# Windowed-attention scores computed head by head, on tiles of 64 rows by 32 columns of the array

## The chip, the core and the metric

One Trainium2 chip, one of its cores. The metric is the device time of one execution in microseconds (us). TensorE (PE) runs matmuls and, beside them, weight loads (PEld); VectorE (DVE), ScalarE (ACT) and GpSimd (POOL) do the elementwise work; SyncE (SP) starts DMAs.

## The reference, cut to what matters

The input is 2048 tokens of 128 channels. A causal attention with 16 heads of 8 channels comes first. Then come six layers of windowed attention with 16 heads of 64 channels, each followed by a gated feed-forward part (FFN). This is one layer's attention; the change lies in its scores, all six times:

```
qkv = x @ Wqkv                                  # 128 -> 3 * 1024
q, k = l2norm(q) * qs, l2norm(k) * ksc          # then rotary tables
sim = einsum('bhwie,bhwje->bhwij', bq, bk2) * 8 # 32 queries of a window, 64 keys: its own window and the one before
attn = softmax(where(mask, -max, sim))
out = einsum('bhwij,bhwje->bhwie', attn, bv2) @ Wo
```

A window has 32 tokens. Everything is float32; only the mask is added as a bfloat16 matmul with an identity.

## The kernel before, in words

The first attention ends at about 500 us. The layers then run as one software pipeline over tiles of 128 tokens (4 windows): 16 tiles a layer, 96 in all. In one slot of the pipeline each engine works on up to five tiles at different stages, in an order written out by hand in its function `chunk`; semaphores carry the dependences. `live` says which stages are on in a slot, `n` counts tiles. Four slots make a chunk; the FFN of 512 tokens is spread over the four slots of a chunk.

TensorE's slot is: `values(n-4)` (probabilities times v), `project(n, 0)` (q), `turn_qk(n-2, 0)` (eight transposes of q into `tb`), `project_out(n-4)`, `turn_qk(n-2, 1)` (k), `project(n, 1)` (k), `turn_probs(n-3)`, `scores(n-2)`, `project(n-2, 2)` (v); FFN matmuls stand between them. The projections share one buffer, `pj`, and both turns share `tb`: `turn_qk(.., 1)` waits on `turn_taken[0]` until ScalarE's `take_q` has emptied it.

The 16 heads are 8 pairs. A transposed q tile has the two heads of a pair in partitions 0 to 63 and 64 to 127. `take_q` (L1381) copies it in two instructions of 64 partitions into `qbd`, a layout that was zeroed once on GpSimd (L1184): head 0's queries beside 32 columns of zeros, and zeros beside head 1's, so that one matmul over all 128 partitions gives the scores of both heads. `scores` (L1519) first puts the mask into both banks of `sb_` (L1523), then issues 32 matmuls of 128 rows by 64 columns of the array with 64 moving columns. The trace has 64 for each tile: a float32 matmul is two passes there, each with its weight load.

ScalarE's slot is: `shift_tile`, `take_v`, `exps`, `take_o`, `copy_qk(n, 0)`, `take_q`, `square_qk(n, 0)`, `take_k`, `square_qk(n, 1)`, `copy_qk(n, 1)`, `take_pt` (L1408, the probabilities' transposes into `ptbd`), `halo`. VectorE's slot has normalisations, rotary products, sums, the softmax (`soft_in`, `denominators`, `soft_out`) and the residual sums.

## Time and profile before

| | |
|---|---|
| runs, median (lowest to highest) | 2200.58 us (2197.61 to 2202.32), 3 runs |
| the profiled execution, its own time | 2197.67 us |
| its span, first to last instruction | 2195.8 us |
| busy: PE, DVE, ACT, POOL | 96%, 89%, 80%, 52% of the span |
| mean granted TensorE clock | 0.985 of full |

The shares are over the whole span. The first attention, up to about 500 us, has other limits than the layers, so the layers are read from windows of their own. An engine's "idle before" says what ended its idle time.

### The profile page before, as it was taken

Reading aid. Unit: us, or ns where it says so; the run is one execution under the profiler, and the core shown is the slowest. Engines: PE = TensorE matmul, PEld = TensorE weight load, DVE = VectorE, ACT = ScalarE, POOL = GpSimd, SP = SyncE. Lnnn points to the kernel's source line nnn. Section 1 sums busy time; section 2 is a strip of 40 time slices with the busy share of each in tenths; the row PEclk is TensorE's granted clock in tenths of the full one; section 3 lists DMA queues with packets and bytes.
Section 4 is the critical chain, followed back from the end, with each engine's and each line's share of the span. In section 5 each row is a group of like instructions: output and inputs, shape, how many; then the busy total and the mean of one; then the engine's idle time right before and its main releaser. Section 6 shows DMA issues by size and latency. Waiting matters only on the chain. (4 is left out here: it accounts for less than half of the span.)

```text
span 2195.8 us, 54297 instructions
## 1 busy us (share of the span) xinstructions
PE 2109.6 (96%) x21396; PEld 1306.9 (60%) x21396; DVE 1943.7 (89%) x2648; ACT 1763.6 (80%) x2142; POOL 1152.2 (52%) x507
## 2 busy tenths in 40 slices
PE   7999999995999999999999999999999999999996
PEld 3333333323666666666666666666676666666663
DVE  7899999535999999999999999999999999999984
ACT  2455656784889999899998899988999989998873
POOL 2100000005767666676676676666766667666650
PEclk8999999998999999999999999999999999999998
DMA  5011200000111111111111111111111111111111
GB/s 149 25 34 34 82 6 7 2 1 25 40 40 38 51 46 34 44 37 49 50 37 43 30 49 56 34 40 30 58 50 37 34 34 55 49 40 32 40 31 29
DMA packets 54961, 87.98 MB, mean 40 GB/s; under 512 B 16373, under 2 KB 37683, under 8 KB 54707
## 3 DMA queue, kind: packets, MB, share of 16 engines
q1 hardware_dynamic: 54707, 84.46, 13.8%
q8 instruction: 176, 2.88, 0.5%
q14 instruction: 78, 0.64, 0.1%
HBM read 29.51 MB, written 4.19 MB: 15 GB/s over the span
## 5 line engine op out<-in xcount | busy, mean ns | idle before, releaser
L1056 POOL TENSOR_TENSOR prod_s<-qk_n,tab 128x1024 f32<-128x1024 f32 x192 | 450.4, 2367 | 506.7 <-DVE qk_n L1212 506.7
L1506 PE MATMUL pj<-wqkv_sb,xs 128*128 128x512 f32 x1152 | 568.2, 616 | 9.8 <-ACT xs L1361 4.7
L1151 POOL TENSOR_TENSOR rnorm<-ssum,minus_half 128x32 f32<-128x32 f32 x96 | 521.2, 5430 | 9.2 <-issue 7.5
L705 ACT ACTIVATE probs<-st 128x1024 f32<-128x1024 f32 (+3 forms) x320 | 273.7, 894 | 170.4 <-PE st L792 89.7
L625 DVE TENSOR_REDUCE mpart<-sc 128x1 f32<-128x512 f32 (+3 forms) x560 | 337.4, 668 | 32.3 <-PE sc L770 16.1
L1506 PEld LDWEIGHTS pj<-wqkv_sb,xs 128*128 128x128 f32 x1152 | 196.9, 191 | 169.6 <-issue 156.5
L1219 DVE TENSOR_TENSOR prod_c<-qk_n,tab 128x1024 f32<-128x1024 f32 x192 | 234.6, 1222 | 4.0 <-POOL tab L1144 0.7
L1226 DVE TENSOR_TENSOR prod_c<-prod_c,prod_s 128x1024 f32<-128x1024 f32 x192 | 234.8, 1223 | 3.3
L1200 DVE TENSOR_REDUCE ssum<-squares 128x16 f32<-128x1024 f32 x192 | 224.7, 1211 | 4.0 <-ACT squares L1372 4.0
L1515 PEld LDWEIGHTS tb<-ident,prod_c 128*128 128x128 f32 x1536 | 176.1, 141 | 84.7 <-issue 84.5
L1372 ACT ACTIVATE squares<-pj 128x1024 f32<-128x1024 f32 x192 | 196.7, 1024 | 28.2 <-PE pj L1506 25.9
L1534 PEld LDWEIGHTS sb<-kt,qbd 128*64 128x64 f32 x6144 | 192.6, 138 | 41.1 <-issue 41.1
L1515 PE MATMUL tb<-ident,prod_c 128*128 128x128 f32 x1536 | 199.9, 273 | 16.6 <-ACT qbd L1386 16.6
L1534 PE MATMUL sb<-kt,qbd 128*64 128x64 f32 x6144 | 205.9, 225 | 0.0
L770 PE MATMUL sc<-k_rows,q_rows 72*128 72x512 bf16 (+3 forms) x640 | 196.7, 361 | 4.6 <-DVE mpart L625 3.5
L1386 ACT ACTIVATE qbd<-tb 64x1024 f32<-64x1024 f32 x192 | 194.6, 1013 | 7.0 <-PE tb L1515 5.9
L1560 PEld LDWEIGHTS ub<-ptbd,v_odd 128*64 128x64 f32 x3072 | 155.7, 138 | 74.5 <-issue 71.5
L1413 ACT ACTIVATE ptbd<-ub 64x1024 f32<-64x1024 f32 x192 | 195.1, 1016 | 3.0 <-PE ub L1545 1.9
L578 POOL CAST nm<-negm 16x128 bf16<-16x128 f32 x16 | 4.5, 280 | 365.3 <-ACT negm L684 365.3
L1560 PE MATMUL ub<-ptbd,v_odd 128*64 128x64 f32 x3072 | 189.3, 225 | 2.1 <-ACT ptbd L1413 1.3
L1568 PE MATMUL ub<-ot,wo_sb 128*128 128x128 f32 x1536 | 187.2, 275 | 2.5 <-ACT ot L1420 2.5
L1568 PEld LDWEIGHTS ub<-ot,wo_sb 128*128 128x128 f32 x1536 | 180.8, 192 | 13.7 <-issue 13.7
(159 smaller groups left out, 3782.2 us busy)
## 6 DMA issues: line engine op xcount, KB each, us to landing
v_odd<-v_even SPq DMA_DIRECT2D x96, 384.0 KB, 3.5
v_odd<-v_even SPq DMA_DIRECT2D x96, 128.0 KB, 3.4
wqkv_sb<-in_L_ffn_Wqkv_dram SPq DMA_DIRECT2D x18, 512.0 KB, 3.7
q_rows<-q_parts SPq DMA_DIRECT2D x48, 96.0 KB
k_rows<-k_parts SPq DMA_DIRECT2D x9, 384.0 KB
wo_sb<-in_L_ffn_Wo_dram SPq DMA_DIRECT2D x6, 512.0 KB, 4.1
rot<-const_rot_dram SPq DMA_DIRECT2D x1, 2048.0 KB, 11.5
w_sb<-in_L_ffn_W_dram SPq DMA_DIRECT2D x6, 341.0 KB
```

The costliest lines, as they stand in the source:

```text
L625: v.tensor_reduce(mpart[b % 2][:, 4 * hh[0] + ii:4 * hh[-1] + ii + 1:4, kc], sc_bank[unit_slot[k] % SC][:, 0:len(hh) * n].rearrange("p (h ...
L705: a.activation(probs[n % 2][:, 2 * r:2 * r + 2, off:BANK], st_bank[r][:, :, off:BANK], ACT.Exp, scale=float(DK) ** -0.5).then_inc(exp_done ...
L1056: eng.tensor_tensor(dst[:, :, ::-1, :], src, table.broadcast_to([P, HEADS, 2, DIM_HEAD // 2]), ALU.mult).then_inc(sin_done[p], 1)
L1151: g.tensor_tensor(rnorm[:].rearrange("p k h -> p (k h)"), ssum[:].rearrange("p k h -> p (k h)"), minus_half[:, 0:2 * HEADS], ALU.pow).then ...
L1200: v.tensor_reduce(ssum[:, p, :], squares[p][:], AX.X, ALU.add).then_inc(summed[p], 1)
L1219: v.tensor_tensor(prod_c[p][:], qk_n[p][:], tab[s][:, 2 * p, :].unsqueeze(1).broadcast_to([P, HEADS, DIM_HEAD]), ALU.mult).then_inc(cos_do ...
L1226: v.tensor_tensor(prod_c[p][:], prod_c[p][:], prod_s[p][:], ALU.add).then_inc(added[p], 1)
L1506: last = pe.matmul(pj[:, r * BANK:(r + 1) * BANK], xs[s][:], wqkv_sb[:, cols], start=True, stop=True)
L1515: last = pe.transpose(tb[:, a * P:(a + 1) * P], prod_c[p][:].rearrange("p h d -> p (h d)")[:, a * P:(a + 1) * P], ident[:])
L1534: last = pe.matmul(sb_[64 * g:64 * g + 64, col:col + 2 * WINDOW], qbd[:, pair, win, :, :].rearrange("p h q -> p (h q)"), kt[s][:, pair, wi ...
L1560: last = pe.matmul(dst, vals[:, col:col + DIM_HEAD], ptbd[:, pair, g, :, h * WINDOW:(h + 1) * WINDOW], start=True, stop=True, skip_group_c ...
L1568: last = pe.matmul(ub[:, 0:P], wo_sb[:, pair, :], ot[:, pair, :], start=(pair == 0), stop=(pair == PAIRS - 1))
```

## The change

Queries are kept as they come out of the transposes, in `qt`, with one copy of 128 partitions and no zero blocks. Each head of each window has its own matmul: 64 rows of the array (the head's 64 channels) by 32 columns (its 32 queries), with the same 64 moving columns. Rows 0 to 63 (first head of a pair) write to the first bank of `sb_`, rows 64 to 127 to the second. The column groups 0 to 3 are the window's parity and the pair's parity. There are 64 matmuls a tile in place of 32, so 128 passes in place of 64. `ptbd` is indexed anew for the new order of the probabilities; its copies and the `values` matmuls keep their number and size. The second mask matmul now stands behind the waits for q, k and the halo.

```
-        qbd = outer_sb("qbd", [P, PAIRS, NW, 2, WINDOW])
-        ptbd = outer_sb("ptbd", [P, PAIRS, 2, 2, 2 * WINDOW])
+        qt = outer_sb("qt", [P, PAIRS, P])
+        ptbd = outer_sb("ptbd", [P, PAIRS, 2 * 2, 2, WINDOW])
...
-                    g.memset(qbd[:], 0.0).then_inc(inits, 1)
...
-                        for h in range(2):
-                            rows = slice(h * half, (h + 1) * half)
-                            last = a.activation(qbd[rows, :, :, h, :],
-                                                tb[rows, :].rearrange("p (a w q) -> p a w q", a=PAIRS, w=NW), ACT.Copy)
-                        last.then_inc(turn_taken[0], 1)
+                        a.activation(qt[:], tb[:].rearrange("p (a t) -> p a t", a=PAIRS), ACT.Copy).then_inc(turn_taken[0], 1)
...
                         for r in range(2):
+                            if r == 1:
+                                for p in range(2):
+                                    pe.wait_ge(turn_taken[p], done(n))
+                                pe.wait_ge(halo_made, done(n))
                             pe.matmul(sb_[:, r * BANK:(r + 1) * BANK], ident_bf[:],
...
-                        for pair in range(PAIRS):
-                            for g in range(2):
-                                for w in range(2):
-                                    win = 2 * w + g
-                                    col = (2 * pair + w) * 2 * WINDOW
-                                    last = pe.matmul(sb_[64 * g:64 * g + 64, col:col + 2 * WINDOW],
-                                                     qbd[:, pair, win, :, :].rearrange("p h q -> p (h q)"),
-                                                     kt[s][:, pair, win * WINDOW:win * WINDOW + 2 * WINDOW],
-                                                     start=False, stop=True, skip_group_check=True)
+                        for a in range(PAIRS // 2):
+                            for w in range(2):
+                                for g in range(2):
+                                    for e in range(2):
+                                        win, pair, row = 2 * w + g, 2 * a + e, (2 * g + e) * WINDOW
+                                        for h in range(2):
+                                            dims = slice(64 * h, 64 * h + 64)
+                                            col = h * BANK + (2 * a + w) * 2 * WINDOW
+                                            last = pe.matmul(sb_[row:row + WINDOW, col:col + 2 * WINDOW],
+                                                             qt[dims, pair, win * WINDOW:(win + 1) * WINDOW],
+                                                             kt[s][dims, pair, win * WINDOW:win * WINDOW + 2 * WINDOW],
+                                                             start=False, stop=True, skip_group_check=True)
```

TensorE's order at the scores of one tile, before the change; `wturn_taken0` and `wturn_taken1` say that q and k have been copied, `halo_made` that the keys of the previous window are there:

```order
L1545 MATMUL ub<-ident,wprobs 128x128 [waits z_made,pv_taken,prob_made]
L1545 MATMUL ub<-ident,wprobs 128x128 x7
L1523 MATMUL sb<-wmask,ident_bf 128x512 [waits sc_taken]
L1523 MATMUL sb<-wmask,ident_bf 128x512
L1534 MATMUL sb<-kt,qbd 64x64 [waits halo_made,wturn_taken1,wturn_taken0]
L1534 MATMUL sb<-kt,qbd 64x64 x31
L1506 MATMUL pj<-wqkv_sb,xs 128x512 [waits v_made,squared1,copied1]
```

The same place in the changed kernel, where the mask is L1522 and the projection L1501:

```order
L1545 MATMUL ub<-ident,wprobs 128x128 [waits z_made,pv_taken,prob_made]
L1545 MATMUL ub<-ident,wprobs 128x128 x7
L1522 MATMUL sb<-wmask,ident_bf 128x512 [waits sc_taken]
L1522 MATMUL sb<-wmask,ident_bf 128x512 [waits halo_made,wturn_taken1,wturn_taken0]
L1534 MATMUL sb<-kt,qt 32x64 x64
L1501 MATMUL pj<-wqkv_sb,xs 128x512 [waits v_made,squared1,copied1]
```

The three waits moved up by one matmul, and 32 score matmuls became 64 of half the columns; nothing else moved on TensorE.

ScalarE's order around `take_q` in one slot, before the change:

```order
L1420 ACTIVATE ot<-ub 128x1024 [waits wo_full,pv_full]
L1366 ACTIVATE yrow<-pj 128x1024 [waits normed0,wproj_full0]
L1386 ACTIVATE qbd<-tb 64x32x32 [waits wsc_full,wturn_full0]
L1386 ACTIVATE qbd<-tb 64x32x32
L1372 ACTIVATE squares<-pj 128x1024 [waits summed0,wproj_full0]
```

The same place in the changed kernel:

```order
L1415 ACTIVATE ot<-ub 128x1024 [waits wo_full,pv_full]
L1365 ACTIVATE yrow<-pj 128x1024 [waits normed0,wproj_full0]
L1383 ACTIVATE qt<-tb 128x1024 [waits wsc_full,wturn_full0]
L1371 ACTIVATE squares<-pj 128x1024 [waits summed0,wproj_full0]
```

Two instructions became one with the same waits; the order around it is the same.

## Rows read from the trace of the kernel before

**Rows 1.** The page: busy time of each engine, and TensorE's granted clock in tenths.

```profile
PE 2109.6 (96%) x21396; PEld 1306.9 (60%) x21396; DVE 1943.7 (89%) x2648; ACT 1763.6 (80%) x2142; POOL 1152.2 (52%) x507
...
PEclk8999999998999999999999999999999999999998
```

**Rows 2.** Windows: start:end, length, busy us of each engine, PEclk, DMA, GB/s.

```profile
560.00:605.80 45.80, 44.37 (x547) 32.04 (x546) 44.96 (x46) 38.35 (x46) 35.06 (x12) 1.00 0.13 36
606.00:1200.00 594.00, 589.10 (x6664) 410.36 (x6662) 559.32 (x655) 538.53 (x654) 405.86 (x151) 1.00 0.15 42
900.00:2100.00 1200.00, 1189.81 (x13383) 828.25 (x13382) 1126.67 (x1317) 1088.85 (x1315) 814.98 (x303) 1.00 0.15 41
```

**Rows 3.** TensorE's timeline, the mask matmuls that mark four slots: start us, length.

```profile
590.41 0.59 PE L1523 MATMUL sb<-wmask,ident_bf 128*128 128x512 bf16 x2
605.76 0.59 PE L1523 MATMUL sb<-wmask,ident_bf 128*128 128x512 bf16 x2
...
1212.07 0.59 PE L1523 MATMUL sb<-wmask,ident_bf 128*128 128x512 bf16 x2
...
1279.62 0.59 PE L1523 MATMUL sb<-wmask,ident_bf 128*128 128x512 bf16 x2
```

**Rows 4.** Waits between 900 and 2100 us: total us, times, longest.

```profile
DVE hid L1277 <- ACT gate L1446: 27.7, 36, 1.7
...
DVE Z L1251 <- PE ub L1568: 17.6, 17, 1.0
...
PE tb L1515 <- ACT qbd L1386: 8.0, 18, 0.4
```

**Rows 5.** TensorE's timeline around the scores of one tile.

```profile
1228.24 1.04 PE L1545 MATMUL ub<-ident,wprobs 128*128 128x128 f32 x8
1229.11 0.59 PE L1523 MATMUL sb<-wmask,ident_bf 128*128 128x512 bf16 x2
1229.63 2.13 PE L1534 MATMUL sb<-kt,qbd 128*64 128x64 f32 x64
1231.70 1.99 PE L1506 MATMUL pj<-wqkv_sb,xs 128*128 128x512 f32 x4
1233.61 0.34 PE L1560 MATMUL ub<-ptbd,v_odd 128*64 128x64 f32 x4
1233.78 0.29 PE L1560 MATMUL ub<-ptbd,v_even 128*64 128x64 f32 x4
...
1235.41 0.29 PE L1560 MATMUL ub<-ptbd,v_even 128*64 128x64 f32 x4
1235.63 1.98 PE L1506 MATMUL pj<-wqkv_sb,xs 128*128 128x512 f32 x4
```

**Rows 6.** TensorE's timeline, narrow windows: two of 0.03 us, weight loads in between.

```profile
1229.63 0.28 PE L1534 MATMUL sb<-kt,qbd 128*64 128x64 f32 x2
...
61.44 0.12 PEld L810 LDWEIGHTS o<-probs,v_ext 128*9 128x9 f32 x8 [0.27 <-issue]
...
61.44 0.30 PE L810 MATMUL o<-probs,v_ext 128*9 128x128 f32 x4
```

**Rows 7.** Groups by line: count, busy us, mean ns, idle before and its releaser.

```profile
L1534 PE MATMUL sb<-kt,qbd 128*64 128x64 f32 x6144 | 205.9, 225 | 0.0
...
L1386 ACT ACTIVATE qbd<-tb 64x1024 f32<-64x1024 f32 x192 | 194.6, 1013 | 7.0 <-PE tb L1515 5.9
...
L1394 ACT ACTIVATE kt<-tb 128x1024 f32<-128x1024 f32 x96 | 98.6, 1027 | 11.4 <-PE tb L1515 10.9
...
L1184 POOL MEMSET qbd<- 128x2048 f32 x1 | 1.9, 1946 | 0.0
```

**Rows 8.** ScalarE's timeline over the same stretch as rows 5.

```profile
1228.44 1.03 ACT L1372 ACTIVATE squares<-pj 128x1024 f32<-128x1024 f32 x1
...
1230.26 2.04 ACT L1413 ACTIVATE ptbd<-ub 64x1024 f32<-64x1024 f32 x2
...
1233.80 1.02 ACT L1379 ACTIVATE v_even<-pj 128x1024 f32<-128x1024 f32 x1 [0.44 <-PE pj L1506]
```

More of the change, by code:

```diff
@@ L1412, in take_pt @@
                             rows = slice(w * half, (w + 1) * half)
-                            last = a.activation(ptbd[rows, :, :, w, :],
-                                                ub[rows, :].rearrange("p (a g q) -> p a g q", a=PAIRS, g=2), ACT.Copy)
+                            last = a.activation(ptbd[rows, :, :, w, :].rearrange("p a e q -> p (a e) q"),
+                                                ub[rows, :].rearrange("p (e q) -> p e q", q=WINDOW), ACT.Copy)
                         last.then_inc(pt_taken, 1)
@@ L1453, in chunk @@
                             if joins(l, c) and k == 1:
-                                a.wait_ge(inits, 4)
+                                a.wait_ge(inits, 3)
                             if 0 in on:
@@ L1525, in scores @@
                                       start=True, stop=False, skip_group_check=True)
-                        for p in range(2):
-                            pe.wait_ge(turn_taken[p], done(n))
-                        pe.wait_ge(halo_made, done(n))
-                        for pair in range(PAIRS):
-                            for g in range(2):
-                                for w in range(2):
-                                    win = 2 * w + g
-                                    col = (2 * pair + w) * 2 * WINDOW
-                                    last = pe.matmul(sb_[64 * g:64 * g + 64, col:col + 2 * WINDOW],
-                                                     qbd[:, pair, win, :, :].rearrange("p h q -> p (h q)"),
-                                                     kt[s][:, pair, win * WINDOW:win * WINDOW + 2 * WINDOW],
-                                                     start=False, stop=True, skip_group_check=True)
+                        for a in range(PAIRS // 2):
[10 more added lines that the diff above has]
+                                                             start=False, stop=True, skip_group_check=True)
                         last.then_inc(sc_full, 1)
@@ L1560, in values @@
                                     last = pe.matmul(dst, vals[:, col:col + DIM_HEAD],
-                                                     ptbd[:, pair, g, :, h * WINDOW:(h + 1) * WINDOW],
+                                                     ptbd[:, h * (PAIRS // 2) + pair // 2, 2 * g + pair % 2, :, :],
                                                      start=True, stop=True, skip_group_check=True)
```

## The prediction, made before the changed kernel ran

> **What bounds the kernel now.** I read the page first, then windows over the layers, then the waits, then TensorE's timeline at the scores.
>
> The page has PE at 96% of the span and the clock at 9 tenths or more in nearly all slices [rows 1]; there the reader sees which engine to suspect, no more, because the first attention is mixed in. The windows settle it: between 900 and 2100 us PE is busy 1189.81 of 1200 us (99.1%) at a granted clock of 1.00, the upper of its two levels (2.4 GHz), DVE 1126.67 (93.9%), ACT 1088.85, POOL 814.98 [rows 2]. So in the layers PE is the bound and DVE stands close behind. The slots are regular: four of them with an FFN take 1279.62 - 1212.07 = 67.55 us, and one slot without it takes 605.76 - 590.41 = 15.35 us [rows 3]. In those early slots the windows look different: DVE is busy 44.96 of 45.80 us (98.2%) and PE 44.37 (96.9%), so they are already DVE's [rows 2]. The waits agree: PE waits for `take_q` in 18 places, 8.0 us in 1200, and hardly for anything else; DVE waits 17.6 us for PE's output projection and 27.7 us for the FFN's gate, which stands behind PE's matmuls [rows 4].
>
> Per chunk of four slots that makes PE 67.0 us of work, 0.45 of waiting for `take_q` (8.0 × 67.55 / 1200), and DVE 63.4 us of work (1126.67 × 67.55 / 1200).
>
> **The change, part by part.**
>
> The score matmuls. Now they take from 1229.63 to 1231.70, where the projection starts: 2.07 us for 64 passes [rows 5]. What sets that pace is the question on which everything hangs. The `values` matmuls have the same size of pass and also two column groups of the array: 60 passes start between 1233.61 and 1235.41, and 56 of them, from 1233.78 on, in 1.63 us, so 29 ns a pass or 58 ns a pass and column group [rows 5]. Is this 29 ns of issue, whichever group, or 58 ns of streaming in each group with the groups side by side? The narrow windows answer for columns: two score matmuls start within 0.03 us and both run on, and at 61.44 four matmuls, on four column groups, and eight weight loads start within 0.037 us [rows 6]. So starts are not spaced by 29 ns, and twelve instructions can start at 3.1 ns each. The 58 ns is streaming of 64 columns in one group.
>
> After the change there are 128 passes on 4 column groups × 2 row halves, 16 for each of the eight. If the halves stream side by side as column groups do, the stream is 16 × 58 = 0.93 us. Starting 256 instructions at 3.1 ns takes 0.79 us, hidden beside it but not by much. What stands around the stream now, 2.07 - 32 × 0.058 = 0.21 us (filling, draining), I keep, and add 0.03 us for starting eight streams and not two. So 1.17 us for 2.07: 0.90 us less a tile, 3.6 us a chunk. No row shows two row halves at work; the bounds are nothing gained (each column group takes its 32 passes in turn, 1.86 + 0.21 = 2.07 us) and 128 passes at 29 ns, 3.74 + 0.21 us, which is 1.88 us more. I take the side of overlap because the nearest rows, four column groups with different moving data, overlap fully.
>
> A rule speaks against it. The Trainium skill, TensorEngine Tiling (Array Packing), section Instruction Overhead, says that each matmul has some 60 cycles of overhead, so that a tiling factor must not come out of a dimension that is already small. At 2.4 GHz that is 25 ns, and 128 passes would take 3.2 us where I say 0.93. The row with four starts inside 0.037 us speaks against an overhead that adds up over tiles, the steady pace of `values` leaves it open.
>
> `take_q`. Two copies of 64 partitions at 1013 ns become one of 128 partitions; the copy of k has that size and takes 1027 ns [rows 7]. ACT saves 1.0 us a tile. ACT isn't the bound, so what counts is PE's wait for this copy, 0.45 us a chunk: I take all of it away.
>
> The zeroing of `qbd` (1.9 us on POOL, once) [rows 7] goes. ScalarE waits for these initial values only in the second slot of the layers, with a whole slot to cover them: nothing. The waits before the second mask matmul cost nothing while q, k and halo are early: PE's idle time before the score matmuls is 0.0 [rows 7]. If one came late, the 0.2 us of that mask would no longer cover it. The new indices of `ptbd` leave both copies at 64 partitions by 1024 and `values` at 64 passes: nothing.
>
> What is late next. A shorter stretch of scores leaves ScalarE less time. From the end of the k projection (1228.24) PE reaches `values` in 5.37 us and `project(n, 0)` in 7.39 us [rows 5]; both shrink by 0.90, to 4.47 and 6.49. For the first, ScalarE must finish `take_pt`, at 1232.30, which is 4.06 us after that moment; for the second `take_v`, at 1234.82, of which 0.44 us was waiting for PE, so 6.14 us [rows 8]. Margins of 0.4 and 0.35 us stay. Were they used up, each 0.1 us would cost 96 × 0.1 = 10 us.
>
> **The sum.** PE's chunk becomes 67.55 - 3.6 - 0.45 = 63.5 us, and DVE has 63.4 us of work. DVE doesn't reach 100%: where it is the bound it reaches 98.2% [rows 2], which makes 63.4 / 0.982 = 64.6 us. This is the larger, so the bound passes to DVE, and I take 64.6: 2.95 us less a chunk. The 96 tiles have 95 steps from mask to mask: four without FFN, then 88 with it, which are 22 chunks of 67.55 us from 605.76 on, then three at the end. The 22 chunks give 65 us. The four before are DVE's and give nothing. The last three give perhaps 0.9 us each, 2.7. Together 68 us off the profiled execution's 2197.7 us, so 2129.7; the runs' median lies 2.9 us above that execution, and half of that added gives 2131 us.
>
> **The rivals.**
>
> DVE is no limit. If DVE's waits (45 us in 1200 for gate and projection) all go because PE is early, PE's 63.5 us hold: 4.05 × 22 = 89, with the ends 95 us, 2103. Against it: the order on both engines is fixed, and slots differ in what they load on each. This is the low bound.
>
> The row halves overlap only in part. At 1.6 us for the scores PE's chunk is 67.55 - 1.9 - 0.45 = 65.2, 2.35 × 22 + 2 = 54 us: 2145.
>
> The change doesn't do what it says: halves of rows share a column group's path and take turns. Scores stay at 2.07 us, and only `take_q` is left, 0.45 × 22 = 10 us: 2190. For it: no row shows halves at once. Against it: nothing in the trace.
>
> Slower: the pace belongs to the pass and not to the stream, because each start or each change of tile has its cost. Place: the 128 passes at L1534. Price from the rows: 29 ns each, 1.88 us more a tile, less 0.11 for `take_q`, × 96 = 170 us: 2370. It decides from the point where the stretch takes over 2.07 + 0.11 = 2.18 us, so 17 ns a pass with its load. For it: the trace never shows a sustained pace under 29 ns. Against it: the four starts in 0.037 us. With the page's 60 cycles in place of the 29 ns, the same sum would give some 2320 us.
>
> **How the numbers follow.** Overlap with DVE or PE as the next bound 0.63 (of it 0.08 near 2103), overlap in part 0.13, turns 0.10, slower by the pass 0.12, something unseen 0.02. The likeliest gives 2131. From 2102 to 2191 the first three are held, 0.86 less what the edges lose: about 8 in 10. A measurement of this kernel can tell about 0.2% (4.4 us) from no change. All of the first three are faster by more than that, except where turns also eat into the margins of ScalarE: faster 0.82, same 0.05, slower 0.13.
>
> **What would show it.** In TensorE's timeline the score stretch of 64 → 128 passes from its first start to the projection's start: 1.17 us if right, 2.07 with turns, 4 with a pace by the pass. A chunk of 64.6 us between mask rows. Windows with DVE at 98% and PE at about 96 to 98%. No PE wait left for the copy of q. DVE's waits for gate and Z much shorter. Wrong would be: a score stretch over 2.18 us; new PE waits for `ptbd` or `v_even`, which would mean that ScalarE's margins were gone; or PE's granted clock under 1.00 in the layers because of more idle time.

## The result

The changed kernel takes 2167.66 us (median of 4 runs, 2165.48 to 2169.72), the kernel before 2199.1 us (4 runs): the ratio is 0.9855, with a 95% interval from 0.9838 to 0.9873. That is 31 us off. The profiled execution is 2168.69 us where that of before was 2197.67, 29.0 us off; the prediction had 68. The direction was right and the time lies inside the range, but less than half of the gain arrived.

The page of the changed kernel, busy time and TensorE's granted clock, as in [rows 1]:

```profile
PE 2057.4 (95%) x27540; PEld 1246.3 (58%) x27540; DVE 1941.1 (90%) x2648; ACT 1661.6 (77%) x2046; POOL 1146.1 (53%) x506
...
PEclk8899999998999999999999999999999999999998
```

PE has 52 us less work than before, ACT 102 us less. So 52 us less work on the engine that was the bound gave 29 us: the rest went into waits. The windows after, with the same columns as [rows 2]:

```profile
560.00:605.80 45.80, 42.91 (x743) 30.18 (x742) 44.97 (x46) 35.12 (x43) 35.00 (x12) 1.00 0.13 37
606.00:1200.00 594.00, 581.43 (x9087) 395.44 (x9085) 571.77 (x669) 512.82 (x631) 413.14 (x154) 1.00 0.16 44
900.00:2100.00 1200.00, 1169.82 (x18314) 797.83 (x18313) 1143.73 (x1337) 1030.54 (x1264) 825.09 (x307) 1.00 0.15 43
```

The clock is still 1.00, the upper level, so no time hides there. From 900 to 2100 us PE is at 97.5% and DVE at 95.3%: two engines near the top and neither at its limit. The mask matmuls that mark a chunk, in TensorE's timeline:

```profile
1199.49 0.59 PE L1522 MATMUL sb<-wmask,ident_bf 128*128 128x512 bf16 x2
...
1215.88 0.59 PE L1522 MATMUL sb<-wmask,ident_bf 128*128 128x512 bf16 x2
...
1265.06 0.59 PE L1522 MATMUL sb<-wmask,ident_bf 128*128 128x512 bf16 x2
```

The first and the last of these rows lie one chunk apart: the chunk from 1199.49 to 1265.06 takes 65.57 us (before 67.55, predicted 64.6). The same value, to 0.02 us, comes back every fourth chunk, so once in each layer. I call it the clean chunk and measure every kernel by it. Three chunks in four are longer, and as regularly: the others of a layer take 66.00, 65.91 and about 66.0 us. Over all 22 chunks the mean is 66.22 us (before 67.56), so what a kernel gains over its whole time is read from the mean.

Two of the disturbances stood in the kernel before as well. VectorE stands for 0.48 us between the maximum and the subtraction of one softmax in each layer, and for 0.23 us ahead of another maximum. Their rows are the same in both kernels but for the line numbers. A third, PE standing in the middle of `values`, is 6.0 us in 5 places now and was 0.9 in one. Waits of the changed kernel from 600 us on, with the columns of [rows 4]:

```profile
PE ub L1560 <- issue: 6.0, 5, 2.4
...
DVE ssx L1233 <- DVE smax L1230: 2.4, 5, 0.5
...
DVE smax L1230 <- issue: 1.2, 5, 0.2
```

Before, the chunk with VectorE's 0.48 us took 67.55 us like the others, because VectorE had slack. After, it takes 66.00 where the clean one takes 65.57. What an engine with slack absorbed now counts in full.

The waits between 900 and 2100 us, after, with the columns of [rows 4]:

```profile
DVE Z L1250 <- PE ub L1568: 17.7, 18, 1.0
...
PE sb L1593 <- DVE hid L1276: 8.2, 16, 0.7
PE sb L1582 <- ACT xr L1428: 7.8, 13, 2.5
...
DVE hid L1276 <- ACT gate L1441: 4.1, 17, 1.3
```

DVE's wait for the gate fell from 27.7 to 4.1 us and PE's for `take_q` is gone. DVE's wait for the output projection stands as it did, 17.7 us, about 1.0 a chunk, and PE has new waits, for `hid` (behind VectorE) and for `xr` (behind ScalarE). PE waits for DVE, and DVE for PE, in the same chunk.

TensorE's timeline around the scores of one tile, after, for [rows 5]:

```profile
1215.01 1.04 PE L1545 MATMUL ub<-ident,wprobs 128*128 128x128 f32 x8
1215.88 0.59 PE L1522 MATMUL sb<-wmask,ident_bf 128*128 128x512 bf16 x2
1216.41 1.49 PE L1534 MATMUL sb<-kt,qt 64*32 64x64 f32 x128
1217.82 1.98 PE L1501 MATMUL pj<-wqkv_sb,xs 128*128 128x512 f32 x4
```

The score stretch is 1217.82 - 1216.41 = 1.41 us: neither 1.17 as predicted, nor 2.07. How the 128 passes are spread in it shows when one asks for longer and longer windows from 1216.40 on, to 1216.66, 1216.75, 1217.10 and 1217.40 (the number at the end counts the passes started by then):

```profile
1216.41 0.45 PE L1534 MATMUL sb<-kt,qt 64*32 64x64 f32 x32
1216.41 0.57 PE L1534 MATMUL sb<-kt,qt 64*32 64x64 f32 x35
1216.41 0.92 PE L1534 MATMUL sb<-kt,qt 64*32 64x64 f32 x70
1216.41 1.23 PE L1534 MATMUL sb<-kt,qt 64*32 64x64 f32 x102
```

The first 32 passes start within 0.25 us: four rounds over eight tiles at some 58 ns a round. That is the full overlap of both row halves. Then the supply breaks: three starts in 0.09 us, and from there one in 10 ns (35 in 0.35 us, 32 in 0.30 us), where eight streams side by side could take one in 58 / 8 = 7.3.

### The profile page after: what moved, and what is told of

It is laid out like the page before. It is cut to its first block and busy times, and to the rows that moved or that the text cites. A ratio compares the mean times of both kernels' runs of the same rounds, so it can differ in the third digit from the quotient of the medians.

```text
span 2166.9 us, 66488 instructions
## 1 busy us (share of the span) xinstructions
PE 2057.4 (95%) x27540; PEld 1246.3 (58%) x27540; DVE 1941.1 (90%) x2648; ACT 1661.6 (77%) x2046; POOL 1146.1 (53%) x506
## 5 line engine op out<-in xcount | busy, mean ns | idle before, releaser
L1501 PE MATMUL pj<-wqkv_sb,xs 128*128 128x512 f32 x1152 | 566.9, 615 | 11.6 <-ACT xs L1360 4.7
L1501 PEld LDWEIGHTS pj<-wqkv_sb,xs 128*128 128x128 f32 x1152 | 197.0, 191 | 168.8 <-issue 153.2
L1560 PEld LDWEIGHTS ub<-ptbd,v_odd 128*64 128x64 f32 x3072 | 163.8, 138 | 81.4 <-issue 75.3
L1560 PE MATMUL ub<-ptbd,v_even 128*64 128x64 f32 x3072 | 187.6, 223 | 0.0
L792 PE MATMUL st<-q_rows,k_rows 75*128 75x512 bf16 (+3 forms) x640 | 183.6, 354 | 1.2 <-ACT probs L705 0.5
L1560 PEld LDWEIGHTS ub<-ptbd,v_even 128*64 128x64 f32 x3072 | 164.2, 139 | 0.0
```

The costliest lines, as they stand in the source:

```text
L1501: last = pe.matmul(pj[:, r * BANK:(r + 1) * BANK], xs[s][:], wqkv_sb[:, cols], start=True, stop=True)
L1560: last = pe.matmul(dst, vals[:, col:col + DIM_HEAD], ptbd[:, h * (PAIRS // 2) + pair // 2, 2 * g + pair % 2, :, :], start=True, stop=True, ...
```

## The experiments

Each kernel changes one thing of the changed kernel ("after"), unless it says otherwise. The stretch runs from the first score pass to the projection; times are medians, ratios are to runs of the kernel before on the same chip. The mean chunk over all 22 is given in the text where it tells something else than the clean one.

| kernel | us | ratio, 95% interval | clean chunk | stretch |
|---|---|---|---|---|
| before | 2199.1 | | 67.55 | 2.06 |
| after | 2167.66 | 0.9855 (0.9838 to 0.9873) | 65.57 | 1.41 |
| after_again | 2168.48 | 0.9853 (0.9833 to 0.9872) | 65.57 | 1.41 |
| half_keys | 2167.28, 1 run | | 65.36 | 1.22 |
| half_pairs | 2149.14 | 0.9784 (0.9763 to 0.9806) | 65.14 | 0.80 |
| runs_of_four | 2177.91, 1 run | | 66.14 | 1.79 |
| halves_apart | 2167.39, 1 run | | 65.57 | 1.41 |
| two_copies | 2172.72 | 0.9881 (0.9865 to 0.9898) | 65.57 | 1.41 |
| one_copy_alone | 2182.9 | 0.9919 (0.9898 to 0.9941) | 66.72 | |
| light_before | 2199.1 | 0.9997 (0.9988 to 1.0007) | | |
| light_after | 2161.83 | 0.9825 (0.9809 to 0.9842) | 65.49 | |
| light_add | 2160.56 | 0.9829 (0.981 to 0.9849) | 65.57 | 1.41 |
| light_power | 2169.3, 2 runs | 0.9868 (0.985 to 0.9886) | 65.52 | 1.41 |
| light_add_power | 2147.55 | 0.977 (0.9753 to 0.9788) | 64.87 | 1.41 |
| out_first | 2164.11 | 0.9843 (0.982 to 0.9866) | 65.05 | 1.41 |
| out_first_again | 2165.97 | 0.9844 (0.9827 to 0.9862) | 65.05 | 1.41 |
| turn_first | 2164.51 | 0.9835 (0.9821 to 0.9848) | 65.47 | 1.41 |
| light_turn_first | 2159.33 | 0.9806 (0.9789 to 0.9822) | 65.47 | 1.41 |
| turn_and_out_first | 2157.54 | 0.9811 (0.9792 to 0.9829) | 64.96 | 1.41 |
| filled | 2156.21 | 0.9803 (0.9786 to 0.982) | 64.96 | 1.41 |

### What sets the score stretch

**half_keys**: the same 128 passes with 32 moving columns; the scores of the second half of each window's keys are left out.

```
-    last = pe.matmul(sb_[row:row + WINDOW, col:col + 2 * WINDOW],
+    last = pe.matmul(sb_[row:row + WINDOW, col:col + WINDOW],
     ...
-                     kt[s][dims, pair, win * WINDOW:win * WINDOW + 2 * WINDOW],
+                     kt[s][dims, pair, win * WINDOW:win * WINDOW + WINDOW],
```

> Each score matmul of the changed kernel gets 32 moving columns (the keys of the previous window) in place of 64; the scores of the other 32 keys are left out. Same 128 passes and 128 weight loads a tile. Theory F (the passes of a tile arrive at a pace of their own, about 10.7 ns each, once a stock of some 32 is used up): the stretch from the first score matmul to the projection stays at 1.42 us, 1.3 at the least. Theory S (the two row halves slow each other while they stream): the streaming part halves and the stretch falls to 0.8 to 0.9 us.

**half_pairs**: 64 passes in place of 128; half of the pairs' scores are left out.

```
-    for a in range(PAIRS // 2):
+    for a in range(PAIRS // 4):
```

> The score matmuls of half the head pairs are left out: 64 passes a tile in place of 128. Theory F: the stretch falls by 64 times 10.7 ns, from 1.42 to about 0.74 us. Theory C (the chunk of four slots is now set by VectorE's work of 64.6 us plus the 0.98 us in which it waits for the output projection): that wait vanishes and nothing more, chunk 64.6 to 64.8 us, time 2138 to 2148 us. Theory P (TensorE still bounds the chunk and only the size of the score term was wrong): chunk 65.87 - 4 x 0.68 = 63.2 us, time about 2108 us.

Half the streaming, with all the instructions, takes only 0.19 us off the stretch (1.22); half the instructions, with the streaming of each pass kept, takes 0.61 off (0.80). So the stretch is set mainly by bringing in 256 instructions, and only in part by streaming. Neither theory put down for half_keys holds as it stands: 1.22 lies between 1.3 to 1.42 (supply alone) and 0.8 to 0.9 (streaming alone). TensorE's timeline of half_keys, windows from 1213.36 to 1213.57, 1213.68, 1214.18 and 1214.43, shows the supply by itself:

```profile
1213.37 0.36 PE L1534 MATMUL sb<-kt,qt 64*32 64x32 f32 x32
1213.37 0.51 PE L1534 MATMUL sb<-kt,qt 64*32 64x32 f32 x36
1213.37 1.01 PE L1534 MATMUL sb<-kt,qt 64*32 64x32 f32 x95
1213.37 1.26 PE L1534 MATMUL sb<-kt,qt 64*32 64x32 f32 x125
```

Here 59 passes start in 0.50 us and 30 in 0.25, one in 8.3 to 8.5 ns, though their streams are half as long (the first 32 start within 0.2 us). So some 8.4 ns for a pass with its weight load, 4.2 ns an instruction, is the pace of supply; in after the streams, which could take one in 7.3, lie close enough to it to make 10 of it.

half_pairs also tests two accounts of the chunk, and fits neither. Its expectation had 64.6 to 64.8 us if VectorE were the bound and 63.2 if TensorE were; it took 65.14 (mean 65.52).

**runs_of_four**: the loops in the order a, g, e, h, w, so that each array tile gets its passes four in a row (two matmuls). The diff is of this one. **halves_apart**: the order a, w, h, g, e, so that four column groups of one row half come first, then four of the other.

```
-    for w in range(2):
-        for g in range(2):
-            for e in range(2):
-                ...
-                for h in range(2):
+    for g in range(2):
+        for e in range(2):
+            for h in range(2):
+                for w in range(2):
+                    ...
```

> The same score matmuls in another order: the two windows of a tile of the array directly behind each other, so four passes in a row on one tile and not two. Theory F: only the number of passes counts, stretch 1.42 us again, within 0.05. Theory O (the pace comes from passes that stand behind an unfinished pass of their own tile): longer runs make it worse, 1.7 us or more.

> The same score matmuls with the four column groups of the first row half ahead of the four of the second, so that the two halves of one column group are eight passes apart and not two. Theory F (about 16.7 ns for each matmul's two passes and two weight loads to arrive): stretch 1.42 us, within 0.05. Theory H (the two row halves of one column group hinder each other when their passes are neighbours): stretch 1.3 us or less.

The order of the halves is of no account (1.41). Longer runs on one tile are dearer: with four passes in a row in place of two the stretch is 1.79 us and the clean chunk 0.57 longer. Why the penalty has this size stays open.

### The copy alone, the scores alone

**two_copies**: after, with `take_q` in two copies of 64 partitions again. **one_copy_alone**: the kernel before with a single copy of 128 partitions; it puts both heads' queries in head 0's columns, and so leaves out the second head's scores.

```
-    a.activation(qt[:], tb[:]..., ACT.Copy).then_inc(turn_taken[0], 1)
+    for h in range(2):
+        rows = slice(h * half, (h + 1) * half)
+        last = a.activation(qt[rows, :, :], tb[rows, :]..., ACT.Copy)
+    last.then_inc(turn_taken[0], 1)
```

> The changed kernel with the copy of the transposed queries in two instructions of 64 partitions again, 1.0 us more a tile on ScalarE. If the copy's term of the sum was right (0.45 us of TensorE wait a chunk), the wait comes back and the time is 2168 + 10 = 2178 us. Theory V (TensorE has slack, VectorE sets the pace): the copy is covered, 2165 to 2172 us. If ScalarE's margins of 0.35 us for v are used up by it: over 2180 us.

> The kernel before with the copy of the queries in one instruction of 128 partitions; it fills only the first head's places of the zero-blocked layout, so the second head's scores are left out. Scores stay at 64 passes. The copy's term of the sum, by itself: TensorE's wait of 0.45 us a chunk goes, chunk 67.55 -> 67.1 us, time 2199.5 - 10 = 2189 to 2191 us. If the wait is only passed on: within 4 us of the kernel before.

The copy alone gives 17 us, the scores alone 26, both 31: they overlap. one_copy_alone beat its expectation (2189 to 2191 us): the chunk fell by 0.83 us and not by the 0.45 of the wait. TensorE's second row of transposes starts 0.60 us earlier in it, and the projection behind them another 0.18; the profile counts only 0.44 of that as waiting. In two_copies PE's wait for the copy is back, 0.4 us a chunk, but DVE's wait for Z is 0.6 us there in place of 1.0: neither the clean chunk (65.57) nor the mean (66.23) feels it, PE simply waits earlier in the same slack. Its median of 2172.72 us can't be told from after's, the intervals overlap.

### Does VectorE's work set the chunk?

**light_after** and **light_before**: VectorE's sum of squares for the keys over 8 of 64 channels, in after and in before; the rest of that sum is left out. **light_add**: in after, the addition of the keys' cosine and sine parts over 8 of 64 channels; the rest of the keys' rotary sum is left out.

```
-    v.tensor_reduce(ssum[:, p, :], squares[p][:], AX.X, ALU.add)
+    v.tensor_reduce(ssum[:, p, :], squares[p][:, :, 0:DIM_HEAD if p == 0 else 8], AX.X, ALU.add)
```

```
-    v.tensor_tensor(prod_c[p][:], prod_c[p][:], prod_s[p][:], ALU.add)
+    few = DIM_HEAD if p == 0 else 8
+    v.tensor_tensor(prod_c[p][:, :, 0:few], prod_c[p][:, :, 0:few], prod_s[p][:, :, 0:few], ALU.add)
```

> The changed kernel with one VectorE instruction a tile made small: the sum of squares for k runs over 8 of 64 channels (the norm of k is left out to that extent), which takes about 1.07 us a tile off VectorE, 4.3 us a chunk. Theory V (VectorE sets the chunk: 64.6 us of work, its 0.98 us wait and 0.3 us of stalls): the bound goes back to TensorE, whose work is 67.55 - 0.45 - 2.6 = 64.5 us, chunk 64.5 to 64.8 us, time 2134 to 2142 us. Theory P (TensorE sets it): chunk 65.9 us, time 2164 to 2172 us.

> The same small VectorE instruction in the kernel before. Both theories have TensorE as the bound there: chunk 67.55 us, time within 3 us of the kernel before (2196 to 2202 us). If the time falls by more than 6 us, VectorE had a share in the bound already before the change.

> The changed kernel with another VectorE instruction made small: for k the sum of cosine and sine product is made for 8 of 64 channels (the rest keeps the cosine product alone). About 1.05 us a tile less on VectorE, 4.2 us a chunk, away from the clamp that ate the last attempt's gain. Theory V (VectorE's chain sets the chunk): TensorE's work of 64.5 us becomes the bound, chunk 64.5 to 64.9 us, time 2137 to 2146 us. Theory P (TensorE sets it already): chunk 65.9 us, 2164 to 2172 us.

light_after did not make VectorE's work less. VectorE's timeline there (start, length):

```profile
1213.24 1.40 DVE L1199 TENSOR_REDUCE ssum<-squares 128x16 f32<-128x1024 f32 x2
1214.75 1.06 DVE L1205 TENSOR_SCALAR ssum<-ssum 128x32 f32<-128x32 f32 x1
1215.73 1.21 DVE L1230 TENSOR_REDUCE smax<-sb 128x16 f32<-128x1024 f32 x1
```

The two sums take 1.40 us in place of 2.34, but the small clamp behind them takes 1.06 in place of 0.18. It now falls beside a GpSimd product that had begun at 1213.40 and takes 2.35, and it ends when that ends. VectorE's load in the clean chunk is 63.20 us, hardly less than in after, so this run says nothing. light_before came out at 2199.1 us and a ratio of 0.9997, as expected for a kernel that TensorE bounds, but VectorE's load in its chunk fell by no more than 0.1 us either. light_add did lighten VectorE. A clean chunk of after and one of light_add, with the columns of [rows 2]:

```profile
936.07:1001.65 65.58, 64.72 (x1012) 44.01 (x1010) 63.27 (x75) 57.06 (x71) 45.89 (x17) 1.00 0.12 34
...
926.98:992.55 65.57, 64.72 (x1012) 44.02 (x1010) 59.96 (x75) 57.05 (x71) 44.75 (x18) 1.00 0.12 34
```

DVE has 3.3 us less work than in after and the chunk is 65.57 us, unchanged to the hundredth; the mean is 66.14 for 66.22. By the medians light_add gains 7 us over after. The traces have the larger part of this at the ends: the first four steps take 56.79 us in place of 59.57, the last three 47.62 in place of 50.02, and the first of the 22 chunks 64.86 in place of 66.65. In the first four steps VectorE's work is the bound. In the last three it has a share, but not alone: they take 49.19 us in after_again, and 47.96 in half_pairs, where only TensorE has less to do. In the 21 chunks behind the first, VectorE's load isn't the bound.

### Whose wait stands behind whose

**out_first**: in slot k = 3, TensorE does `project_out` ahead of `ffn_out`, and VectorE `add_ffn` behind the first normalisation and cosine product. out_first_again repeats it in 5 rounds beside after_again, which is the changed kernel itself.

```
-    if mlp and k == 3:
-        ...
-        ffn_out(f)
     if 4 in on:
         ...
         project_out(n - 4)
+    if mlp and k == 3:
+        ...
+        ffn_out(f)
...
```

> In the fourth slot of a chunk TensorE does the output projection before the last FFN matmuls, and VectorE adds the FFN's result after the first normalisation and cosine product, not before the residual sum. Nothing else changes. Theory C: VectorE's 0.98 us wait for the output projection goes, chunk 65.87 -> 64.6 to 65.0 us, time 2143 to 2152 us. Theory P: the order is of no account, the chunk stays at 65.6 to 66.0 us, time 2163 to 2172 us.

> The order with the output projection ahead of the last FFN matmuls again, with more rounds. Its chunk was 65.48 us against 65.89 us, which is 22 x 0.41 = 9 us; its time showed 3.5 us. If the chunk is what counts: 2157 to 2164 us, and faster than the changed kernel beside it. If the gain is lost elsewhere: within 4 us of it.

> The changed kernel again, as the control for the next run on the same chip: 2164 to 2171 us, chunk 65.9 us.

The wait for Z goes and the clean chunk falls by 0.52 us, to 65.05, just outside the 64.6 to 65.0 expected; the mean falls by 0.3 to 0.4 (65.91 and 65.86). Both times missed what was expected if the chunk counts (2143 to 2152, then 2157 to 2164), and the whole time cannot be told from that of after_again: the intervals overlap.

**turn_first**: in slot k = 1, `feature(f, 1)`, which waits for `hid`, goes behind `turn_qk(n - 2, 1)`. **turn_and_out_first**: that and out_first. **light_turn_first**: turn_first with light_add's edit (the same part is left out).

```
-    if mlp and k == 1:
-        feature(f, 1)
     ...
     if 2 in on:
         turn_qk(n - 2, 1)
+    if mlp and k == 1:
+        feature(f, 1)
```

> Kernel after, with one order changed: in TensorE's second slot (k = 1) the tile's two turn transposes of queries and keys go ahead of feature(f, 1) instead of behind it. No work is left out. Theory of the cycle: the 65.57 us of a steady chunk run along a chain that passes through the wait of feature(f, 1) for hid[0] (0.34 us a chunk) and VectorE's wait for the output projection (0.98 us). The transposes that now lie ahead need nothing late, so the wait for hid[0] goes, and the VectorE wait shrinks by up to 0.88; the clean chunk comes to 64.7 to 65.2 us and the time to 2150 to 2160 us. Rival, amount of work: TensorE or VectorE sets the chunk by what it does, the order is of no account, 65.57 us and 2164 to 2172 us. Second rival: the later feature(f, 1) makes GELU's input late for the next slot, a new wait takes the place of the old one, 65.6 us or more.

> The order of turn_first and that of out_first together; no work is left out. Theory of the cycle: neither the wait for hid[0] nor that for the output projection is left in the chain, and the clean chunk is VectorE's own work and small waits, 64.6 to 64.9 us, 2148 to 2158 us. Rival, amount of work on TensorE or an order of no account: as out_first, 65.05 us in the clean chunk and 2161 to 2168 us.

> turn_first, with the addition of the key's cosine and sine parts over 8 of its 64 channels as in light_add, which leaves out the rest of the key's sum. Theory of the cycle: light_add gave nothing in the steady chunk (65.57 us) because the chain through TensorE and GpSimd stayed as it was; with that chain cut the lighter VectorE counts, and the clean chunk comes to 64.1 to 64.7 us. Rival, TensorE's amount of work: 65.4 us or more, as in light_add. If turn_first falls short and this one doesn't, VectorE's work is the second bound; if both stand at 65.5, it is TensorE's.

turn_first missed its expectation: PE's wait for `hid` is gone, but `feature(f, 1)` had been lying between the two turns and had hidden the copy `take_q`; a wait of 0.45 us a chunk for it came in its place (6.8 us in 15 times). The chunk fell by 0.1. light_turn_first missed too, at the same 65.47, and shows once more that VectorE's load is not what sets it. turn_and_out_first came to 64.96 us, just above its 64.6 to 64.9, and to 2157.54, inside its 2148 to 2158.

**light_power**: GpSimd's power over 16 of 32 sums, the queries' norm used for the keys too; the keys' own norm is left out. **light_add_power**: with light_add's edit as well, so both parts are left out.

```
-    g.tensor_tensor(rnorm[:]..., ssum[:]..., minus_half[:, 0:2 * HEADS], ALU.pow)
+    g.tensor_tensor(rnorm[:, 0, :], ssum[:, 0, :], minus_half[:, 0:HEADS], ALU.pow)
...
-    v.tensor_tensor(qk_n[p][:], raw[s][p][:], rnorm[:, p, :]..., ALU.mult)
+    v.tensor_tensor(qk_n[p][:], raw[s][p][:], rnorm[:, 0, :]..., ALU.mult)
```

> Kernel after, with GpSimd's power over 16 of the 32 sums of squares of a tile; the keys' own norm is left out, and the queries' is used for both. The power should fall from 5.43 us to near 2.9 us. Theory of the cycle: on the way from VectorE's Z to xr, VectorE's own row of operations ends 0.1 us ahead of GpSimd's power (the layer norm's power starts at 1226.56, its input is there at 1226.44), so only 0.1 us goes: clean chunk 65.45 us, time within 3 us of after. Rival, GpSimd's load counts for itself: it has 2.5 us less a tile, 10 us a chunk, and the chunk falls by more than 0.3 us.

> light_add and light_power together; it leaves out the rest of the keys' sum of cosine and sine parts and the keys' own norm. Neither alone shortens the way from Z to xr: the lighter VectorE finds GpSimd's power ahead (17.25 us to fbias either way), the lighter GpSimd finds VectorE. Theory of the cycle: together they do, by 0.7 to 0.8 us, TensorE's wait for xr (0.46 us) goes, and the clean chunk comes to 65.0 to 65.2 us. Rival, TensorE's or VectorE's amount of work alone sets the chunk: 65.5 us as in light_add, because the one is unchanged and the other has already been taken away without effect.

This pair decides. From VectorE's Z to `xr` two ways run side by side: VectorE's own operations and GpSimd's products and power. In after they end within 0.1 us of each other. VectorE's timeline after:

```profile
1212.62 0.29 DVE L1250 TENSOR_TENSOR Z<-ub,Y 128x128 f32<-128x128 f32 x1 [0.98 <-PE ub L1568]
...
1223.72 1.23 DVE L1225 TENSOR_TENSOR prod_c<-prod_c,prod_s 128x1024 f32<-128x1024 f32 x1
...
1226.27 0.17 DVE L1264 TENSOR_SCALAR frstd<-mv 128x4 f32<-128x4 f32 x1
...
1227.76 0.53 DVE L1269 SCALAR_TENSOR_TENSOR fbias<-mv,frstd 128x4 f32<-128x4 f32 x1
```

and GpSimd's:

```profile
1216.51 4.71 POOL L1056 TENSOR_TENSOR prod_s<-qk_n,tab 128x1024 f32<-128x1024 f32 x2 [4.95 <-DVE qk_n L1211]
1221.16 5.44 POOL L1151 TENSOR_TENSOR rnorm<-ssum,minus_half 128x32 f32<-128x32 f32 x1
1226.56 1.02 POOL L1162 TENSOR_TENSOR frstd<-frstd,minus_half 128x4 f32<-128x4 f32 x1
```

Lightening VectorE alone changes nothing (65.57), lightening GpSimd alone 0.05 us (65.52); together they give 0.70 (64.87, a little more than the chain let expect). The means say the same: 66.14, 66.21 and 65.57 for 66.22. Neither an amount of work on VectorE nor one on GpSimd does that, a chain with two parallel branches does. One clean chunk of light_add_power:

```profile
925.81:990.68 64.87, 64.51 (x1013) 44.03 (x1010) 59.68 (x75) 57.08 (x71) 34.02 (x18) 1.00 0.12 35
```

**filled**: turn_and_out_first, with `feature(f, 0)` also moved, between the two turns.

```
-    if mlp and k == 1:
-        ...
-        feature(f, 0)
     if 2 in on:
         turn_qk(n - 2, 0)
+    if mlp and k == 1:
+        ...
+        feature(f, 0)
```

> turn_and_out_first with feature(f, 0) also moved, behind the first of the two turn transposes of slot k = 1, so that it lies between the two. No work is left out. In turn_and_out_first nearly all that TensorE still waits for is ScalarE's copy take_q between these transposes (7.1 us in 16 times, 0.45 us a chunk), a wait that feature(f, 1) covered before it was moved. Theory of the cycle: this cover brings it back, the clean chunk is 64.5 to 64.7 us and the time 2149 to 2156 us. Rival: feature(f, 0) is later by 0.9 us, GELU and hid[0] with it, and the wait only moves, 64.96 us or more and 2157 us or more.

The clean chunk misses its expectation (64.96 for 64.5 to 64.7), the time (2156.21) lies 0.2 us above its 2149 to 2156. One clean chunk of filled:

```profile
934.60:999.57 64.97, 64.77 (x1012) 43.95 (x1010) 63.52 (x75) 57.04 (x71) 45.92 (x17) 1.00 0.12 35
```

PE is busy 64.77 of 64.97 us and waits for nothing that the profile shows in this chunk: here it is at its own work, and an order has nothing left to give. DVE is busy 63.52 us; 0.2 of the rest is waiting, and some 1.3 us are short gaps between its instructions, which stand in every kernel. In the other chunks of a layer filled still waits (65.3 to 65.8 us; mean 65.77 for 66.22). filled is the fastest kernel that computes everything: 0.9803 (0.9786 to 0.982), below the interval of after, some 11 us faster by the medians. Its gain over turn_and_out_first can't be told from nothing.

## Why the prediction missed

**The row halves overlap: right.** The first 32 passes of a tile start as predicted, on all eight tiles. The rivals with turns and with a pace of 29 ns a pass are out, and with them the 60 cycles a matmul from the Trainium skill, TensorEngine Tiling (Array Packing), section Instruction Overhead: added up they would make 25 ns for each, and the row with 32 starts within 0.25 us has one pass in 8 ns, or one matmul of two passes in 16. Behind that burst the runs show 17 ns a matmul in half_keys and 20 in after, still under 25, but no longer far from it. So the rivals that priced the instruction were off in size and right in kind: what binds from the 33rd pass on is a pace by the instruction.

**The score stretch: mis-sized.** The gain was 0.65 us a tile, not 0.90. The step that failed is "Starting 256 instructions at 3.1 ns takes 0.79 us, hidden beside it". That pace was read from twelve instructions at 61.44, in front of which the weight loads had stood still for 0.27 us [rows 6], so they could have piled up. It holds only for a short piece; beyond the first 32 passes the measured 10 ns for a pass with its load is 5 ns for each instruction, and 4.2 with the streams halved. With 1.41 us in place of 1.17, PE's work is 64.7 us a chunk, not 63.5.

**The bound passes to DVE at 64.6: wrong.** This is the larger miss. The figure fits what DVE needs for itself: take its wait for Z off the clean chunk of after, 65.57 - 0.98 = 64.59 us, or off that of half_pairs, 65.14 - 0.55 = 64.59. No run with all of DVE's work reached it; filled came nearest, at 64.96. But the sum let DVE run at 98.2% without asking whether its wait for the output projection, 17.6 us before [rows 4], would go. It didn't move at all. PE has 64.7 us of work, DVE 63.3 and some 1.3 of short gaps, so both need 64.6 to 64.7 us, in a fixed order, and they are heavy in different slots. Half of the chunk is paced by PE, the other half by DVE with GpSimd and ScalarE. TensorE's timeline after shows the place where the PE half begins:

```profile
1241.82 1.95 PE L1568 MATMUL ub<-ot,wo_sb 128*128 128x128 f32 x16
1244.11 1.94 PE L1593 MATMUL sb<-xn,w_sb 128*114 128x512 f32 x4 [0.34 <-DVE hid L1276]
```

and VectorE's where it ends:

```profile
1278.19 0.30 DVE L1250 TENSOR_TENSOR Z<-ub,Y 128x128 f32<-128x128 f32 x1 [0.97 <-PE ub L1568]
```

From 1244.11 the chain runs over PE, through two slots, to the output projection behind `ffn_out`, for which DVE waits at 1278.19. From such a Z (1212.62) it runs on through DVE's normalisation, products and layer norm statistics to `xr`, on which PE waits 0.5 us, then through the next tile's softmax on DVE and ScalarE, GELU and `hid`, on which PE waits 0.34 us, and the circle is closed: 34.1 us in the one half, 31.5 in the other.

Two score stretches lie in PE's half, and if both counted, half_pairs would have gained 2 × 0.61 = 1.2 us a chunk. It gained 0.43. The first of the two doesn't count, because ScalarE has become as late as PE there. Its copy `take_o` (L1415) stands at the end of a row that begins with the squares at 1248.68 and has no gap, and PE's output projection needs it. In after the two arrive together; in half_pairs PE waits:

```profile
1256.93 1.01 ACT L1415 ACTIVATE ot<-ub 128x1024 f32<-128x1024 f32 x1
1257.05 1.04 PE L1510 MATMUL tb<-ident,prod_c 128*128 128x128 f32 x8
1257.99 2.05 PE L1568 MATMUL ub<-ot,wo_sb 128*128 128x128 f32 x16
...
1251.07 2.05 PE L1568 MATMUL ub<-ot,wo_sb 128*128 128x128 f32 x16 [0.32 <-ACT ot L1415]
```

The first three rows are of after, the last is of half_pairs. Elsewhere in this chunk of after the next matmul starts 0.87 or 0.88 us after the first of eight transposes, here after 0.94. Counted from the start of PE's half, the output projection starts at 13.9 us in both kernels. So one stretch of the four counts in half_pairs, the one of the last slot, and of its 0.61 us another 0.2 go before `values`, which now wait for ScalarE's `ptbd`: 0.42 us are left, as measured. half_keys agrees: 0.19 us less a stretch, 0.21 less a chunk. The prediction worked out ScalarE's margins before `values` and before `project(n, 0)` and left out this third one. In the kernel before, the copy ended at 1272.44 and the projection began at 1272.65, with 0.44 us of ScalarE's waiting for PE ahead of it (at 1268.13, a wait like that in [rows 8]): 0.65 us in all, which a stretch shorter by 0.65 uses up.

**take_q: right in kind, too small.** The wait went. Alone it was worth 17 us, more than the 10 predicted (0.83 us a chunk, not 0.45).

**The ends.** The first four steps gave 1.1 us (predicted nothing), the last three nothing (predicted 2.7; in after_again 0.9). The first four are VectorE's by light_add; the last three shrink with VectorE's work and with TensorE's.

**Where the 39 missing us are.** 22 chunks × 0.98 us, the wait for Z, are 21.6. The mean chunk lies another 66.22 - 65.57 = 0.65 us over the clean one, 14 us in all: 8 of these are three bad chunks (66.65 at the start, 70.19 and 68.11 at the end of the 22), 6 are the smaller disturbances in the others. The ends make 2.7 - 1.1 = 1.6. Of the 1.5 us that are left, 1.3 lie ahead of the first mask and 0.2 behind the last. Of the bad chunks one part can be seen in TensorE's timeline after:

```profile
1944.81 0.27 PE L1560 MATMUL ub<-ptbd,v_odd 128*64 128x64 f32 x1
1947.43 0.37 PE L1560 MATMUL ub<-ptbd,v_odd 128*64 128x64 f32 x2 [2.36 <-issue]
```

PE stands for 2.36 us in the middle of a row of equal matmuls that have waited for nothing, and the profile names no engine that it waits for, only the issue. The kernel before has one such stall there, of 0.85 us. It isn't alone: from 600 us on PE stands like this, for more than 0.15 us each time, 15 times in after (15.3 us: 6.3 at the scores, 6.0 at `values`, 2.1 at projections, 0.9 at a mask) and once in the kernel before. The changed program has 66488 instructions for 54297, and its instruction queue moved 224 packets for 176. The other runs go with this count. The three kernels with the scores of before, 54201 to 54297 instructions, stand 0.9 to 1.9 us, half_pairs with 54200 stands 4.6, all others, with 66488 or 66584, stand 7.8 to 18.5. In half_pairs the two bad chunks at the end are 67.58 and 65.12 us. That the stalls are the supply of instructions is likely from this; no run changed the count and nothing else.

**Open.** What fixes the 5 ns an instruction; why four passes in a row on a tile are slower; what the long stalls near the end of the layers come from. Where the 0.98 us of the clean chunk stand is shown: orders alone brought back 0.61 of them (filled), two branches lightened together 0.70 (light_add_power). The 14 us of disturbances are described, and only in part explained.

## What to carry to other kernels

When the bound is about to pass from one engine to another that is nearly as loaded, don't take the larger of the two loads. Look at the waits which each has for the other, and ask of each what would make it go; where a chain runs through both, only the part of the saving that lies in the chain counts, and a third engine beside it, here ScalarE, can use up even that. Afterwards the order of a few instructions is worth as much as the work. To find out whether an engine's load or a chain sets the time, lighten each parallel branch alone and then both together. And price the start of many small matmuls by a long run of them: a short burst shows a pace that isn't kept.

## What the runs showed of the hardware

- Eight array tiles, each 64 rows by 32 columns, worked side by side at their full rate for 32 passes (one start in 7 to 8 ns), and then at one pass with its weight load in 10 ns; with 32 moving columns in 8.3 to 8.5 ns (half_keys).
- The same 128 passes took 1.41 us in an order that changes the tile at every matmul, 1.79 us with two matmuls (four passes) in a row on each tile.
- VectorE's clamp of 32 columns (a tensor_scalar) takes 0.18 us in after and took 1.06 us in light_after, where it started inside a GpSimd product and ended with it. The reductions and additions of VectorE kept their 1.2 us beside GpSimd's work. The Trainium skill, SBUF — State Buffer, section SBUF: two separate sides, says that VectorE and GpSimd share a pair of ports, and that an instruction of VectorE in a two-port mode is held until GpSimd's has ended; the clamp agrees. By the same page an addition of two SBUF inputs would be held as well; the 1.23 us of the addition at 1223.72, in the middle of GpSimd's power (1221.16 to 1226.60), don't show that.
